# State-space scan of one layer: GpSimd's stepped states two chunks at a time, two PSUM accumulators, part of the output projection ahead of the last gate

**Trace summary.** One profiled execution on the slowest core, in us unless ns is written; L12 is line 12 of the kernel. 1 busy time (PEld: TensorE's weight loads), 2 busy tenths in 40 slices (PEclk: granted clock), 3 DMA queues, 4 the chain that ended last, 5 costly groups with the idle time before them and its releaser, 6 DMA issues.

```text
span 1002.6 us, 15480 instructions
## 1 busy us (share of the span) xinstructions
PE 827.8 (83%) x6268; PEld 701.6 (70%) x6268; DVE 475.7 (47%) x944; ACT 377.9 (38%) x719; POOL 347.4 (35%) x355
## 2 busy tenths in 40 slices
PE   5757766579959999999985779857999999988457
PEld 3533245356549999999983468737999999987343
DVE  1262246668445323222244754535565555643862
ACT  0121114956114555555521255423444444423110
POOL 0600002488433344343301744434344333401520
PEclk9776978799977999999997999987999999997655
DMA  9300003000000234212103000010113112000000
GB/s 374 122 0 1 0 6 162 1 0 1 1 0 1 85 106 179 73 64 78 42 28 162 0 1 1 2 47 1 64 64 124 67 64 99 29 1 1 4 2 23
DMA packets 9951, 52.11 MB, mean 52 GB/s; under 512 B 2246, under 2 KB 3224, under 8 KB 5784
## 3 DMA queue, kind: packets, MB, share of 16 engines
q1 hardware_dynamic: 9880, 51.12, 13.9%
HBM read 50.56 MB, written 0.56 MB: 51 GB/s over the span
## 4 chain that ended last, share of the span: by engine, by line
PE 72%; DVE 14%; POOL 4%; ACT 4%; issue 4%; DMA 1%; POOLq 0%; SPq 0%; ACTq 0%; DVEq 0%
PE PS L416 51%; PE PS L617 11%; PE PS L778 7%; DVE bc L1635 2%; DVE xn L1344 1%; PE PS L426 1%; DMA bc<-w_tok_dram 1%; POOL rstd L908 1%; POOL bc L983 1%; POOL bc L952 1%; DVE st L1330 1%; POOL bc L951 1%; DVE bc L1651 1%; DVE bc L1490 1%; DVE misc L1654 1%
## 5 line engine op out<-in xcount | busy, mean ns | idle before, releaser
L416 PE MATMUL PS<-bc 32*32 32x68 f32 (+11 forms) x1686 | 155.4, 319 | 49.7 <-DVE bc L1825 14.6
L416 PEld LDWEIGHTS PS<-bc 17*32 17x32 f32 (+8 forms) x1686 | 99.4, 147 | 90.3 <-DVE bc L1825 16.3
L416 PE MATMUL PS<-bc_r 128*128 128x272 f32 x704 | 138.1, 293 | 5.9 <-DVE w_in L1720 5.4
L963 POOL TENSOR_TENSOR ring_r<-ring,bc_r 128x512 fp32r<-128x512 f32 x64 | 84.0, 1315 | 149.6 <-ACT bc_r L1168 149.6
L1000 POOL TENSOR_TENSOR ring_r<-ring,bc_r 128x768 fp32r<-128x768 f32 x44 | 81.2, 1846 | 137.3 <-ACT bc_r L1257 137.3
L617 PE MATMUL PS<-bc_r 128*119 128x256 f32 (+1 forms) x640 | 123.3, 281 | 0.0
L416 PEld LDWEIGHTS PS<-bc_r 128*128 128x128 f32 x704 | 113.3, 193 | 6.2 <-POOL ring_r L1000 5.6
L1567 DVE TENSOR_TENSOR bc_r<-w_in,bc_r 128x544 fp32r<-128x544 f32 x64 | 46.5, 727 | 139.9 <-ACT bc_r L1184 139.9
L416 PE MATMUL PS<-bc_r,ring_r 128*128 128x272 f32 x352 | 103.4, 294 | 0.0
L416 PE MATMUL PS<-ring_r,bc_r 128*128 128x272 f32 x512 | 101.8, 294 | 0.6 <-issue 0.6
L416 PE MATMUL PS<-bc,cst 128*128 128x272 f32 (+3 forms) x266 | 72.5, 452 | 29.2 <-DVE bc L1534 18.8
(11 more groups left out here) (257 smaller groups left out, 1491.8 us busy)
## 6 DMA issues: line engine op xcount, KB each, us to landing
ring<-ws_dram SPq DMA_DIRECT2D x11, 1536.0 KB, 6.9
ring<-ws_dram SPq DMA_DIRECT2D x16, 1024.0 KB, 4.8
bc<-w_cat_dram SPq DMA_DIRECT2D x1, 3080.0 KB, 16.7
bc<-w_o_dram SPq DMA_DIRECT2D x2, 1024.0 KB, 14.6
ring<-w_all_dram SPq DMA_DIRECT2D x8, 256.0 KB, 5.2
bc<-patches_dram SPq DMA_DIRECT2D x1, 1632.0 KB
w_in<-w_in_dram SPq DMA_DIRECT2D x1, 1024.0 KB, 4.8
cst<-consts_dram SPq DMA_DIRECT2D x1, 843.5 KB, 4.4
```

The source lines that it names most:

```text
L416: return nc.tensor.matmul(dst, lhsT, rhs, start=start, stop=stop)
L963: nc.gpsimd.tensor_tensor(lo1[:, q % RING1, :], raw1[:, q % RING1, :], as_f32(hi1[:, q % RING1, :]), ALU.subtract).then_inc(sem("w_lo"), 1)
```

**Timings so far.**

| what | value |
| --- | --- |
| time, median of 3 runs | 1005.75 us (1004.16 to 1010.43) |
| the profiled execution: its own time, its span | 1004.52 us, 1002.6 us |
| busy: PE / DVE / ACT / POOL | 83% / 47% / 38% / 35% |
| first scan of this stage starts | 183.2 us |
| first stepped chunk starts, ends on GpSimd | 188.4 us, 206.9 us |
| projection starts, ends on TensorE | 277.2 us, 287.8 us |
| one decay on ScalarE (into PSUM) | 0.69 us |
| four stepped exponentials (strided write) | 4.0 us |

**Reference program.**

```python
xz = norm(h) @ W_in.T                      # 1024 columns: x and res
x, res = xz[..., :512], xz[..., 512:]
xc = silu(causal_conv4(x, conv_w) + conv_b)
delta = softplus(xc)
# for each channel and state n, along the 17 tokens of an image:
hs[n, t] = exp(-exp(A_log[n]) * delta[t]) * hs[n, t-1] + xc[t] ** 2
y = sum_n(hs[n]) * xc
out = (y * silu(res) + D * xc) @ W_out.T   # added to h
```

**Patch.**

- GpSimd steps the four states of two chunks in one operation (256 elements), in place in the planes that hold the decays; these are laid out state, image, token. There are two such groups, each with a buffer of its own.
- The accumulators alternate between banks 4, 5 and 6, 7; decays have two pairs of banks instead of three. TensorE sums the scanned planes of chunks 0 and 1, then the stepped ones of both; then the scanned ones of chunk 2 and six of chunk 3, the stepped ones of both, and the last six of chunk 3.
- The gates of chunks 0 and 1 are put between scans of chunk 2, the gates of 2 and 3 behind the scans.
- The projection goes chunk by chunk over five banks; chunks 0 to 2 wait for the third gate only.
- The convolution of the last chunk is done by TensorE with four diagonal matrices that GpSimd builds; the squares of xc move from GpSimd to ScalarE; the stepped exponentials are interleaved one by one with the decays.

```diff
@@ -212,15 +212,13 @@
                     (4, TOK), (4, 128), (4, 128), (4, D), (6, 256)])
         assert f0b <= HEAD + TAIL - 14544, f0b
 
-        (xpad, cv, xc, delta, bx, sres, hs_ring), mend = carve(
-            BC, 0, [(INNER, BATCH * (SEQ + 3)), (INNER, TOK), (INNER, TOK), (INNER, TOK), (INNER, TOK),
-                    (INNER, TOK), (RINGS, TOK)])
-        STEP = STEPPED * BATCH
-        (a_st, h_st0, t_st), mend = carve(BC, mend, [(2, SEQ - 1, STEP), (SEQ, STEP), (STEP,)])
-        assert mend <= HEAD + TAIL
-        (h_st1,), end = carve(RING, RING1 * W1C, [(SEQ, STEP)])
-        assert end <= 4 * PIECE
-        h_st = (h_st0, h_st1)
+        PAIR = 2 * STEPPED * TOK
+        (cv, xc, delta, bx, sres, hs_ring, st0, st1), mend = carve(
+            BC, 0, [(INNER, TOK), (INNER, TOK), (INNER, TOK), (INNER, TOK), (INNER, TOK), (RINGS, TOK), (PAIR,), (PAIR,)])
+        assert mend <= HEAD + TAIL, mend
+        (xpad,), _ = carve(BC, mend - PAIR, [(INNER, BATCH * (SEQ + 3))])
+        stepped = [v.rearrange("p (n t) -> p n t", t=TOK) for v in (st0, st1)]
+        taps = w_tmp[:, :, :].rearrange("p a b -> p (a b)")
 
         flat_in = w_in[:, :, :].rearrange("p a b -> p (a b)")
         (act_f1,), end = carve(flat_in, 0, [(3, TOK)])
@@ -543,8 +541,17 @@
                 pe.wait_ge(sem("ld_m"), 48)
                 for m in range(8):
                     b = 2 * (m % 4)
-                    if m >= 4:
-                        pe.wait_ge(sem("m_in"), m - 3)
+                    if m == 4:
+                        pe.wait_ge(sem("m_in"), 4)
+                        pe.wait_ge(sem("m_taps"), 1)
+                        for s in range(2):
+                            rows = xpad[:, INNER - 1, :].rearrange("p (b t) -> p b t", b=BATCH)[:, 16 * s:16 * s + 16, :]
+                            for k in range(4):
+                                last = mm(PS[:, 6 + s, 0:HALF].rearrange("p (b t) -> p b t", t=SEQ),
+                                          taps[:, 128 * k:128 * k + 128], rows[:, :, k:k + SEQ], k == 0, k == 3)
+                        last.then_inc(sem("m_conv3"), 1)
+                    if m == 7:
+                        pe.wait_ge(sem("m_xc"), INNER)
                     for s in range(2):
                         for c in range(KD):
                             last = mm(PS[:, b + s, 0:HALF], w_in[:, c, 128 * m:128 * m + 128], half(xT[:, c, :], s),
@@ -552,31 +559,49 @@
                     last.then_inc(sem("m_x"), 1)
 
                 pe.wait_ge(sem("m_in"), 8)
-                for c in range(INNER):
-                    if c >= 1:
-                        pe.wait_ge(sem("m_t1"), c)
-                    for n in range(SCANNED):
+
+                def plane_sum(c, plane, n):
+
+                    for s in range(2):
+                        last = mm(PS[:, 4 + 2 * (c % 2) + s, 0:HALF], ident, half(plane, s), n == 0, n == STATE - 1)
+                    return last
+
+                def scanned_sums(c, planes):
+
+                    for n in planes:
                         k = SCANNED * c + n
                         pe.wait_ge(sem("m_hs"), k + 1)
-                        for s in range(2):
-                            last = mm(PS[:, 6 + s, 0:HALF], ident, half(hs_ring[:, k % RINGS, :], s), n == 0, n == STATE - 1)
+                        if n == 0 and c >= 2:
+                            pe.wait_ge(sem("m_t1"), c - 1)
+                        last = plane_sum(c, hs_ring[:, k % RINGS, :], n if c < INNER - 1 or n < 6 else n + STEPPED)
                         last.then_inc(sem("m_sum"), 1)
-                    if STEPPED:
-                        pe.wait_ge(sem("m_hp"), c + 1)
-                        for n in range(STEPPED):
-                            plane = h_st[c % 2][:, :, BATCH * n:BATCH * (n + 1)].rearrange("p t b -> p b t")
-                            for s in range(2):
-                                last = mm(PS[:, 6 + s, 0:HALF].rearrange("p (b t) -> p b t", t=SEQ), ident,
-                                          plane[:, BATCH // 2 * s:BATCH // 2 * (s + 1), :], False, n == STEPPED - 1)
-                    last.then_inc(sem("m_sp"), 1)
-                pe.wait_ge(sem("m_y"), INNER)
-                for i in range(TILES):
-                    b = 4 + i % 4
-                    if i >= 4:
-                        pe.wait_ge(sem("sum_h"), nth_sum("m", i - 4))
-                    for c in range(INNER):
-                        last = mm(PS[:N[i], b, 0:D], cv[:, c, T0[i]:T0[i] + N[i]], w_out[:, c, :], c == 0, c == INNER - 1)
-                    last.then_inc(sem("sum_ps"), 1)
+
+                def stepped_sums(c):
+
+                    pe.wait_ge(sem("m_hp"), c // 2 + 1)
+                    for n in range(STEPPED):
+                        last = plane_sum(c, stepped[c // 2][:, STEPPED * (c % 2) + n, :],
+                                         SCANNED + n if c < INNER - 1 else 6 + n)
+                    if c < INNER - 1:
+                        last.then_inc(sem("m_y_ps"), 1)
+
+                scanned_sums(0, range(SCANNED))
+                scanned_sums(1, range(SCANNED))
+                stepped_sums(0)
+                stepped_sums(1)
+                scanned_sums(2, range(SCANNED))
+                scanned_sums(3, range(6))
+                stepped_sums(2)
+                stepped_sums(3)
+                scanned_sums(3, range(6, SCANNED))
+                pe.wait_ge(sem("m_y"), INNER - 1)
+                for c in range(INNER):
+                    if c == INNER - 1:
+                        pe.wait_ge(sem("m_y"), INNER)
+                    for i in range(TILES):
+                        last = mm(PS[:N[i], i, 0:D], cv[:, c, T0[i]:T0[i] + N[i]], w_out[:, c, :], c == 0, c == INNER - 1)
+                        if c == INNER - 1:
+                            last.then_inc(sem("sum_ps"), 1)
 
 
             def acc(i):
@@ -935,26 +960,27 @@
                 for c in range(INNER):
                     last = nc.gpsimd.memset(xpad[:, c, :].rearrange("p (b t) -> p b t", b=BATCH)[:, :, 0:3], 0.0)
                 last.then_inc(sem("m_pad"), 1)
-                for c in range(INNER):
-                    pool.wait_ge(sem("m_xc"), c + 1)
-                    nc.gpsimd.tensor_tensor(bx[:, c, :], xc[:, c, :], xc[:, c, :], ALU.mult).then_inc(sem("m_bx"), 1)
-                pool.wait_ge(sem("m_bx"), INNER)
-                for c in range(INNER if STEPPED else 0):
-                    ap, hp = a_st[:, c % 2, :, :], h_st[c % 2]
-                    b_c = bx[:, c, :].rearrange("p (b t) -> p t b", t=SEQ)
-                    many = lambda a: a.rearrange("p (n b) -> p n b", b=BATCH)
-                    pool.wait_ge(sem("m_ap"), STEPPED * (c + 1))
-                    if c >= 2:
-                        pool.wait_ge(sem("m_sp"), c - 1)
-                    link(nc.gpsimd.tensor_copy(many(hp[:, 0, :]), bc(b_c[:, 0, :].unsqueeze(1), [128, STEPPED, BATCH])))
+                pool.wait_ge(sem("ld_m"), 48)
+                for k in range(4):
+                    last = nc.gpsimd.tensor_scalar(taps[:, 128 * k:128 * k + 128], ident, m_small[:, INNER - 1, k:k + 1], 1.0,
+                                                   ALU.mult, ALU.mult)
+                last.then_inc(sem("m_taps"), 1)
+                for g in range(2):
+                    chunks = slice(2 * g, 2 * g + 2)
+                    now = lambda t: stepped[g].rearrange("p n (b t) -> p n b t", t=SEQ)[:, :, :, t]
+                    pair = lambda a: a.rearrange("p (c n) b -> p c n b", c=2)
+                    b_t = lambda t: bc(bx[:, chunks, :].rearrange("p c (b t) -> p c b t", t=SEQ)[:, :, :, t].unsqueeze(2),
+                                       [128, 2, STEPPED, BATCH])
+                    pool.wait_ge(sem("m_bx"), 2 * g + 2)
+                    pool.wait_ge(sem("m_ap"), 2 * STEPPED * (g + 1))
+                    link(nc.gpsimd.tensor_copy(pair(now(0)), b_t(0)))
                     for t in range(1, SEQ):
-                        link(nc.gpsimd.tensor_tensor(t_st, ap[:, t - 1, :], hp[:, t - 1, :], ALU.mult))
-                        ins = nc.gpsimd.tensor_tensor(many(hp[:, t, :]), many(t_st),
-                                                      bc(b_c[:, t, :].unsqueeze(1), [128, STEPPED, BATCH]), ALU.add)
+                        link(nc.gpsimd.tensor_tensor(now(t), now(t), now(t - 1), ALU.mult))
+                        ins = nc.gpsimd.tensor_tensor(pair(now(t)), pair(now(t)), b_t(t), ALU.add)
                         if t < SEQ - 1:
                             link(ins)
                     ins.then_inc(sem("m_hp"), 1)
-                    pool.wait_ge(sem("m_hp"), c + 1)
+                    pool.wait_ge(sem("m_hp"), g + 1)
             if stop >= 4:
                 for q in range(C1):
                     if q == 3:
@@ -1114,8 +1140,15 @@
                         ins = A(dst[:, s, :, 3:], PS[:, 2 * m + s, 0:HALF].rearrange("p (b t) -> p b t", t=SEQ), ACT.Copy)
                     ins.then_inc(sem("m_in"), 1)
```

(72 more changed lines are left out.)

**Predicted.** GpSimd was taken as the new bound: pairs at 193 to 225 and 236 to 267 us, then planes (15 us) and projection (9 us), ending at 291 us against 288. Expected 1008 us, range 993 to 1024.

**Effect.** The kernel now needs 0.79% more time.

| | before | after |
| --- | --- | --- |
| median | 1005.75 us (13 runs, 1003.61 to 1010.43) | 1014.91 us (13 runs, 1010.5 to 1017.09) |
| ratio, 95% interval | | 1.0079 (1.0062 to 1.0096) |
| profiled execution: its time, its span | 1004.52, 1002.6 us | 1010.5, 1008.7 us |
| from the norm ahead of the stage to the first scan | 37.8 us | 37.0 us |
| first scan to the end of the projection | 104.6 us | 112.1 us |

A forecast was written before the change was run, and what follows sets the result against it.

The forecast's parts named there:

- first pair starts: GpSimd's first two-chunk group was to start at 193 us, its eight exponentials interleaved with decays.
- one pair: GpSimd's stepping of two chunks was to take 31 us, at about 1.95 us a step.
- one step (multiplication, addition, issue): On GpSimd, 0.8 to 1.0 us per 256-element operation; with issue about 1.95 us a step.
- idle between the pairs: GpSimd was to idle about 11 us: VectorE's first-gate stall holds back the second pair's last exponentials.
- fourteen planes behind the second pair: On TensorE, eight stepped and six scanned planes after GpSimd's second pair were to take 15 us.
- the sum: First pair 193 to 225 us, second 236 to 267, then planes 15 us and projection 9 us: 291 us.
- the stride of all operands: GpSimd's operands all at a stride of 17 elements: 0.8 to 1.0 us per operation, against 0.64 us packed.
- The packed operation: A packed 256-element GpSimd operation was put at 0.64 us, from 128 elements in 0.48 and 476 in 0.91 us.
- start the scans earlier: Convolution on TensorE and squares on ScalarE were to start the scans about 1 us earlier.
- The prediction's way to a faster kernel: GpSimd's stride costs nothing more, a step takes 1.5 us, TensorE binds again: 994 us; chance of faster 0.24.
- strides add up for every operand: Slower case on GpSimd: a step takes 2.3 us and the kernel ends near 1021 us; chance of slower 0.33.
- counts as the same: Outcome class for the whole kernel's time: same 0.43, against faster 0.24 and slower 0.33.

**Why the prediction was right.**

**The main cause.** The kernel got 0.8% slower because the stage now ends with GpSimd, which finishes its second pair of chunks only at 269.9 us, and 11.6 us of that are idle time: the last of the pair's eight exponentials stands on ScalarE behind a decay that waits for a scan that VectorE holds back at the first gate, and that gate waits for GpSimd's first pair. (A gate is the product of a chunk's summed states with the other branch, three operations on VectorE; a decay is the exponential that feeds one scan.) With the second pair's exponentials issued a chunk earlier and nothing else changed, the kernel took 1005.64 us, 0.9997 of before (0.9982 to 1.0013), against 1014.91 us, and GpSimd had no idle time between the pairs.

**Point by point.** The prediction said that the bound would move from TensorE to GpSimd, and gave a time for each piece. On the trace:

| piece | predicted | measured |
| --- | --- | --- |
| first pair starts | 193 us | 192.0 us |
| one pair | 31 us | 32.9 and 33.5 us |
| one step (multiplication, addition, issue) | 1.95 us | 2.02 us |
| idle between the pairs | about 11 us | 11.6 us |
| second pair ends | 267 us | 269.9 us |
| fourteen planes behind the second pair | 15 us | 15.1 us |
| the projection | 9 us | 8.8 us |
| end of the projection (before: 287.8) | 291 us | 293.8 us |

The mechanism was right, the stall at the first gate and its round to the last exponential included. The mis-sized term is the pair: 31 us were given, and the two took 32.9 and 33.5, 4.4 us more together (3.4 more than in the sum, whose first pair runs from 193 to 225 us). The first pair started 1.0 us early and the idle time was 0.6 us longer, so the stage ended 2.8 us behind the forecast 291 us, and so 6.0 us behind the kernel before where 3 were forecast. The second pair is the longer one: two of its operations took 1.3 and 1.5 us instead of 0.76 and 1.11 while VectorE ran the second gate.

The forecast of 1008 us was 6.9 us too low: it gave 2.3 us of the 9.2 by which the kernel became slower. The range of 993 to 1024 us was wide enough to hold that. Of the 6.9 us, 2.8 are in the stage; some 3 more are what the medians show beyond the traced runs. No run settles where those lie. The kernel with the exponentials a chunk earlier has them too: its stage is 3.0 us shorter than before and starts 0.7 us earlier, and its median is the same. So the main cause accounts for what the stage lost, and an equal median does not mean an equal stage.

**A reason that was wrong beside a size that was nearly right.** The prediction put GpSimd's slowness down to the stride of all operands. With the buffers token first, so that a token's 256 elements are packed, the multiplication took 0.738 us against 0.764 with three strided operands: 3%, not the 25% and more that the prediction allowed; and where VectorE stood still, both took 0.72 to 0.73 us. The packed operation had been put at 0.64 us by drawing a line from 128 elements to a row of 476, which was a subtraction with a broadcast operand and a mean over two shapes (0.91 us; the 476 elements alone took 0.98). The kernel before had a nearer row in the same stage, the squares over 544 elements (groups by shape, 165 to 285 us):

```profile
L940 POOL TENSOR_TENSOR bc<-bc 128x544 f32<-128x544 f32 x3 | 4.1, 1353 | 6.2 <-ACT bc L1118 6.2
```

A line from 0.48 us at 128 elements to 1.35 us at 544 gives an estimate of 0.75 us at 256, without any stride, and 0.74 to 0.76 was measured. So the packed price was too low and the stride's price for the multiplication too high, and the two errors nearly cancelled: 0.8 to 1.0 us had been taken for each operation, the multiplication came out below that and the addition above, and that their sum was 1.88 us beside the 1.8 that was used is luck. Only the addition, which also has a broadcast operand, pays much for the layout: 1.11 against 0.86 us. The Trainium skill, GPSIMD Engine Reference, section 7 (Performance pitfalls for Q7 kernels), gives about 50% more per element for kernels on GpSimd's Q7 cores once the byte step of a read is over 8. The rows do not bear that out for the multiplication (3% at a step of 68 bytes); the addition (29%) comes nearer. What in the addition's pattern costs was not tried apart.

**What the parts were worth.** Pairing chunks saves GpSimd 19 us of work (85.2 us in four chunks, 66.4 us in two pairs), yet the kernel with one chunk per operation took 1015.56 us, within 1 us of the changed one, since the pair starts later, then waits, and leaves more planes to sum behind it. Once the wait is gone, pairing does pay: the kernel with the pairs and the earlier exponentials took 1005.64 us, 9.9 us less than the one with four single chunks, in which GpSimd never idles either. The image-first layout is even: with it undone the time was 1014.83 us, because GpSimd's 8.8 us less are met by strided writes on ScalarE and strided reads on TensorE. The projection ahead of the last gate gains 4.3 us on the trace; with the projection tile by tile behind the last gate again, the kernel took 1017.87 us, 3.0 us over the changed one. That the convolution of the last chunk on TensorE and the squares on ScalarE start the scans earlier shows as 0.8 us in the trace, where 1 us was forecast; no run took them alone.

**The other side.** The prediction's way to a faster kernel was a step of 1.5 us on GpSimd. That did not come: even packed, a step took 1.74 us. The way back that the runs found leads over the idle time, not over the step. Nor did strides add up for every operand, which the prediction had put at 2.3 us a step: a step took 2.02 us. The measured 1.0079 counts as the same, which had the largest chance, 0.43.

**What to carry to other kernels.**

When an engine is given larger units of work, look for the last input of each unit and follow what stands in front of it in its producer's order: here one exponential of 0.7 us, queued behind a buffer wait, held up 33 us of work by 11.6 us, and issuing it earlier gave back 9.3 us of the kernel's time. A long idle time on an engine, such as VectorE's 13.9 us at the gate, is not a cost by itself (it was still 13.8 us in the faster kernel); it costs what else waits behind it. When a price is read off a line between two rows, take rows of the same operation and of one shape. A layout serves one engine at another's expense, so sum it over writer, stepper and reader before it is called a gain.

**What the runs showed of the hardware.**

- GpSimd, two fp32 inputs, 128 partitions: the multiplication took 0.47 to 0.48 us for 128 elements and 0.74 to 0.76 us for 256, packed or at a stride of 17 elements. The addition with a broadcast operand took 0.53 to 0.55 us (packed, but for the broadcast operand; not in place) and 0.66 us (strided) for 128, and 0.86 and 1.11 us for 256.
- GpSimd and VectorE slowed each other while VectorE ran an operation whose inputs both lie in SBUF. In the kernel with the earlier exponentials, at VectorE's second gate (L1553 is the gate's last operation, 0.79 us where GpSimd stands still; L978 is GpSimd's multiplication, which beside scans took 0.76 us, L979 its addition, 1.11):

```profile
242.89 1.11 POOL L978 TENSOR_TENSOR bc<-bc 128x256 f32<-128x256 f32 x1
243.42 1.16 DVE L1553 SCALAR_TENSOR_TENSOR bc<-bc,m_small 128x544 f32<-128x544 f32 x1
244.08 1.47 POOL L979 TENSOR_TENSOR bc<-bc 128x256 f32<-128x256 f32 x1
```

  Beside scans, which have one input in PSUM, the strided multiplication and addition took 0.76 and 1.11 us, and with VectorE idle 0.73 and 1.07.
- ScalarE's exponential over 512 elements took 0.71 us written image first and 1.17 us written at a stride of 256 elements.
- TensorE summed the first four planes after 13 us of idle time in 6.4 us, at a granted clock of 0.61, on its way from 1.2 to 2.4 GHz; then a plane took 0.93 us at 1.00. Windows of the kernel after (us, then busy us and counts of PE, PEld, DVE, ACT and POOL, then the granted clock, DMA share and GB/s):

```profile
224.80:231.30 6.50, 6.47 (x17) 5.01 (x18) 0.01 (x1) 0.00 (x0) 0.00 (x0) 0.61 0.01 3
231.30:251.70 20.40, 20.40 (x88) 16.18 (x86) 20.26 (x20) 8.83 (x13) 14.22 (x15) 1.00 0.00 0
269.90:276.00 6.10, 6.08 (x17) 4.76 (x18) 0.00 (x0) 0.00 (x0) 0.00 (x0) 0.64 0.01 3
```

  Both stalls on GpSimd are followed by such a stretch. Idle time of TensorE is thus paid with more time behind it: 2.7 us behind the first wait (6.4 us against 4 x 0.93) and 2.1 us behind the second (15.1 us against 14 x 0.93). In the kernel with the earlier exponentials the granted clock was 0.61 again in the 6.4 us behind the second wait, though that wait was 6.4 us and not 18.2.
